# Layer norm of all nodes ahead of the neighbour sum: inside its stage, or in a stage of its own

**Profile.** How to read it: one execution, slowest core, us unless ns; L and a number is a source line. 1 busy time by engine, 2 the same in 40 slices (tenths; PEclk the granted TensorE clock), 3 DMA queues, 4 the chain that set the end, 5 groups by cost and what they waited for, 6 DMA issues and landing times. The chain is left out here.

```text
span 1813.4 us, 36020 instructions
## 1 busy us (share of the span) xinstructions
PE 1560.3 (86%) x9584; PEld 1297.9 (72%) x9584; DVE 1149.1 (63%) x3860; ACT 638.9 (35%) x1349; POOL 698.7 (39%) x1336
## 2 busy tenths in 40 slices
PE   5899999999999934999999559989618999999994
PEld 5788888888888823888888426555307888888894
DVE  5457777777777766556655356666685666666652
ACT  2323333333333311322233152222205565555562
POOL 0122232233222112767767304333404555455551
PEclk9899999999999966999999869999859999999997
DMA  6233434433333344333323434555341222222223
GB/s 108 86 120 132 149 139 148 149 131 130 130 130 139 102 160 148 53 50 48 50 49 52 101 106 157 195 195 194 110 191 31 41 35 38 38 35 35 38 37 93
DMA packets 85362, 184.70 MB, mean 102 GB/s; under 512 B 19789, under 2 KB 62539, under 8 KB 81291
## 3 DMA queue, kind: packets, MB, share of 16 engines
q1 hardware_dynamic: 57386, 128.02, 21.4%
q0 software_dynamic: 22656, 31.07, 10.8%
q10 hardware_dynamic: 5280, 25.17, 3.5%
HBM read 132.66 MB, written 54.99 MB: 103 GB/s over the span
## 5 line engine op out<-in xcount | busy, mean ns | idle before, releaser
L1056 PE MATMUL bank<-ffn_w_in_parts,ffn_x_t 128*128 128x512 f32 x1416 | 361.7, 404 | 1.7 <-DVE ffn_w_in_parts L1195 1.6
L1080 PE MATMUL bank<-ffn_w_out_parts,ffn_hidden_t 128*128 128x256 f32 x2124 | 285.2, 288 | 19.6 <-DVE ffn_hidden_t L1185 19.6
L1056 PEld LDWEIGHTS bank<-ffn_w_in_parts,ffn_x_t 128*128 128x128 f32 x1416 | 259.4, 191 | 56.0 <-DVE ffn_w_in_parts L1195 5.1
L1080 PEld LDWEIGHTS bank<-ffn_w_out_parts,ffn_hidden_t 128*128 128x128 f32 x2124 | 263.5, 192 | 25.1 <-issue 16.0
L659 PE MATMUL bank<-support,attn_probs_t 128*128 128x512 f32 x650 | 247.8, 414 | 5.7 <-DVE attn_probs_t L533 5.3
L624 PE MATMUL bank<-h_t,attn_h_tile 128*128 128x512 f32 (+1 forms) x1092 | 248.8, 382 | 3.9 <-POOL attn_h_tile L493 3.9
L624 PEld LDWEIGHTS bank<-h_t,attn_h_tile 128*128 128x128 f32 x1092 | 197.0, 189 | 46.1 <-issue 4.1
L521 ACT CAST attn_probs_t<-bank 128x512 fp32r<-128x512 f32 (+1 forms) x182 | 98.7, 557 | 358.5 <-PE bank L633 358.5
L1020 POOL DMA_INDIRECT x<-ffn_y,ffn_dst x118 | 196.5, 1665 | 54.5 <-issue 54.5
L1122 ACT ACTIVATE ffn_silu_or_gelu<-bank,w_b_in 128x128 f32<-128x128 f32 x472 | 134.6, 368 | 156.0 <-PE bank L1067 156.0
L661 PE MATMUL bank<-support,attn_probs_t 128*128 128x256 f32 x676 | 185.5, 281 | 0.0
(11 more groups left out here) (248 smaller groups left out, 2336.5 us busy)
## 6 DMA issues: line engine op xcount, KB each, us to landing
adj_tile<-in_adj SPq DMA_DIRECT2D x25, 1663.5 KB, 7.4
mask<-attn_mask ACTq DMA_DIRECT2D x26, 832.0 KB, 3.4
nbr_mask<-mask SPq DMA_DIRECT2D x26, 832.0 KB, 5.6
w_w_in<-in_w SPq DMA_DIRECT2D x16, 512.0 KB, 10.1
w_w_in<-in_w_t SPq DMA_DIRECT2D x16, 512.0 KB, 4.1
w_w_out<-in_w SPq DMA_DIRECT2D x1, 4096.0 KB, 20.2
x<-attn_x_out SPq DMA_DIRECT2D x26, 128.0 KB, 1.7
xn<-attn_x_normed SPq DMA_DIRECT2D x26, 128.0 KB, 2.3
```

The source lines that it names most:

```text
L1056: ins = pe.matmul(bank[2 + 2 * slot + b][:, :], XT[:, slot, xp, k, :], WIP[:, wp, k, b * CH:(b + 1) * CH], start=n == 0 and k == 0, stop=n ...
L1080: ins = pe.matmul(bank[7][:, 0:D], HTT[:, hp, k, :], WOP[:, wp, k, :], start=n == 0 and k == 0, stop=n == 2 and k == KH - 1)
```

**Starting point.**

- time, median of 3 runs: 1808.58 us (1804.75 to 1815.38)
- profiled execution, its own time: 1815.38 us
- span of its trace: 1813.4 us
- TensorE matmul busy: 1560.3 us (86%)
- VectorE busy: 1149.1 us (63%)
- ScalarE busy: 638.9 us (35%)
- `neighbours` in the trace: first instruction 1031.70 us
- its product L1380 (matmul): x676, 169.1 us busy, 390 ns each

**Reference program.**

```python
def _layernorm(x, axis=-1, eps=1e-05):
    m = jnp.mean(x, axis=axis, keepdims=True)
    v = jnp.var(x, axis=axis, keepdims=True)
    return (x - m) / jnp.sqrt(v + eps)

def _L1_gnn_ref(x, adj, W, b):
    agg = jnp.matmul(adj, x)
    out = jnp.matmul(agg, W.T) + b
    return jax.nn.relu(out)

x = x + _L0_gnn_ref(_layernorm(x), adj, ...)
x = x + _L0_ffn_ref(_layernorm(x)[None], ...)[0]
x = x + _L1_gnn_ref(_layernorm(x), adj, L1_gnn_W, L1_gnn_b)      # this layer
x = x + _L1_ffn_ref(_layernorm(x)[None], ...)[0]
```

**Modification.** The normalization leaves `neighbours` and becomes a function `normalize`, called just before it, as a stage of its own with a barrier behind it. It works in spans of 8, 8, 6 and 4 tiles. VectorE computes the lower part of span n-1 after the statistics of span n. In `neighbours`, tile 0 is handled by the same steps as every other tile, the loads of the masks come first in SyncE's queue, and the products wait for no part of `XH`.

```diff
+def normalize(nc, a, x, parts):
+    SPAN = [(0, 8), (8, 16), (16, 22), (22, T)]
+    with ExitStack() as ctx:
+        s = Stage(nc, ctx, "comb")
+        X, Y = s.sb("x", [P, T, D]), s.sb("normed", [P, T, D])
...
+            @block.sync
+            def _(sp):
+                for (lo, hi), there in zip(SPAN, loaded):
+                    sp.dma_start(X[:, lo:hi, :], by_tile[:, lo:hi, :]).then_inc(there, 16)
+            @block.vector
+            def _(dve):
...
+                for n, (lo, hi) in enumerate(SPAN):
+                    dve.wait_ge(loaded[n], 16)
+                    for t in range(lo, hi):
+                        dve.bn_stats(ST[:, t, :], X[:, t, :]).then_inc(chain, 1)
+                    link.n += hi - lo
+                    dve.wait_ge(chain, link.n)
+                    row_statistics(dve, link, ST, MV, var_ready, std_ready, lo, hi, n + 1)
+                    dve.scalar_tensor_tensor(SHIFT[:, lo:hi], MV[:, 0, lo:hi], -1.0, MV[:, 1, lo:hi],
+                                             ALU.mult, ALU.mult).then_inc(shift_ready, 1)
+                    if n:
+                        rest(n - 1)
+                rest(len(SPAN) - 1)
+            @block.scalar
+            def _(act):
+                def norm(n):
+                    lo, hi = SPAN[n]
+                    act.wait_ge(shift_ready, n + 1)
+                    for t in range(lo, hi):
+                        act.activation(Y[:, t, :], X[:, t, :], ACT.Identity, bias=SHIFT[:, t:t + 1],
+                                       scale=MV[:, 1, t:t + 1]).then_inc(normed, 1)
+                    act.wait_ge(normed, hi)
+                    act.copy(parts[:, lo:hi, 0, :], Y[:, lo:hi, :]).then_inc(hi_ready, 1)
+                for n, (lo, hi) in enumerate(SPAN):
+                    square_root(act, MV, var_ready, std_ready, lo, hi, n + 1)
+                    norm(n)
@@ neighbours, sync
-                for (g0, gn), there in zip(GS, all_loaded):
-                    sp.dma_start(X[:, g0:g0 + gn, :], by_tile[:, g0:g0 + gn, :]).then_inc(there, 16)
@@ neighbours, tensor
-                    if known(t) and t == 0:
-                        pe.wait_ge(parts_ready, g + 1)
@@ neighbours, scalar
-                for g in range(G):
-                    norm(g)
-                    if g % 2 == 0:
-                        even(0, 0, g, True)
@@ neighbours, vector
-                statistics(0)
-                for g in range(G):
-                    if g + 1 < G:
-                        statistics(g + 1)
-                    lower(g)
-                    if g % 2 == 0:
-                        odd(0, 0, g + 1, True)
...
-                    if very_first:
-                        return
-                    add(t - 1, 1 - slot, first)
+                    if not very_first:
+                        add(t - 1, 1 - slot, first)
                     odd(t, slot, 1, first)
...
@@ build
+                normalize(nc, a, a["x1"], XH)
                 neighbours(nc, a, bank, XH, a["turned"][1][0], LG, w)
```

More of the change, by code:

```diff
@@ L669, in _, with rest @@
                 tiles(pe, T, step)
+def normalize(nc, a, x, parts):
[3 more added lines that the diff above has]
+        X, Y = s.sb("x", [P, T, D]), s.sb("normed", [P, T, D])
+        MV, ST, SHIFT = s.sb("mean_var", [P, 4, T]), s.sb("row_sums", [P, T, 6]), s.sb("shift", [P, T])
+        loaded = [s.sem(f"x_loaded{i}") for i in range(len(SPAN))]
+        chain = s.sem("dve_chain")
+        var_ready, std_ready, shift_ready = s.sem("variance_ready"), s.sem("std_ready"), s.sem("shift_ready")
+        normed, hi_ready = s.sem("normed"), s.sem("hi_ready")
+        by_tile = x[0:NP, :].rearrange("(t p) d -> p t d", p=P)
+        with nc.Block() as block:
+            @block.sync
[4 more added lines that the diff above has]
+            def _(dve):
+                link = Chain(dve, chain)
+                def rest(n):
+                    lo, hi = SPAN[n]
+                    dve.wait_ge(hi_ready, n + 1)
+                    dve.tensor_tensor(parts[:, lo:hi, 1, :], Y[:, lo:hi, :], parts[:, lo:hi, 0, :], ALU.subtract)
+                for n, (lo, hi) in enumerate(SPAN):
[13 more added lines that the diff above has]
+                def norm(n):
+                    lo, hi = SPAN[n]
+                    act.wait_ge(shift_ready, n + 1)
[7 more added lines that the diff above has]
+                    norm(n)
@@ L1312, in neighbours @@
         bf = [bank[i][:, :].bitcast(BF16) for i in range(2)]
[L1314 to L1319, removed]
         with nc.Block() as block:
@@ L1338, in _ @@
                 assert (T - 2) // 2 * 2 == 8 + w.PIECES
-                by_tile = a["x1"][0:NP, :].rearrange("(t p) d -> p t d", p=P)
-                for (g0, gn), there in zip(GS, all_loaded):
-                    sp.dma_start(X[:, g0:g0 + gn, :], by_tile[:, g0:g0 + gn, :]).then_inc(there, 16)
                 tiles(sp, T, step, head=8)
@@ L1444, in flip_out @@
                     act.copy(AGT[:, slot, :, :], bank[4 + slot][:, 0:D].rearrange("p (k n) -> p k n", k=KD)).then_inc(agt_ready, 1)
[L1446 to L1454, removed]
-                for g in range(G):
-                    norm(g)
-                    if g % 2 == 0:
-                        even(0, 0, g, True)
                 def step(t, uses, slot, first, last):
-                    if first and slot == 0:
-                        return
                     for g in range(0, G, 2):
@@ L1541, in step @@
                     odd(t, slot, 3, first)
-                    finish(t - 1, uses - (1 - slot), 1 - slot, first)
+                    if not very_first:
+                        finish(t - 1, uses - (1 - slot), 1 - slot, first)
                     if last:
```

**Estimate beforehand.** All 26 tiles' normalization, a ScalarE-VectorE relay, bounds tile 0. Normalization to 1068, border 1.5, mask 5.9 and tile 0 11.5 us end near 1087 instead of 1077.7: +9.3 us, 1808.6 to 1818 us, range 1811 to 1825.

**Outcome.** The kernel now needs 0.56% more time.

| | before | after |
|---|---|---|
| time, median (range) | 1807.82 us (1804.75 to 1815.38), 6 runs | 1819.13 us (1814.20 to 1821.43), 6 runs |
| ratio to before, 95% interval | | 1.0056 (1.0033 to 1.0080) |
| profiled execution, its own time | 1815.38 us | 1819.35 us |
| span of its trace | 1813.4 us | 1817.8 us |
| TensorE matmul busy | 1560.3 us | 1551.0 us |

The kernel became slower by 0.56%, which on 1808 us is 10.1 us (6 to 14.5). The two profiled executions differ by only 4 us: the one of before was the slowest of its six runs, and reached the changed stage 3.9 us later (1031.70 against 1027.77 us). So the traces are compared by times counted from the start of the stage in each. From there to the end of the trace it is 781.7 us before and 790.0 after, 8.3 us more.

What follows compares the result with a forecast made beforehand.

Steps and rivals of the forecast that it cites:

- its main step: Start of the neighbour sum: mask load, transposes and all tile 0 products come behind the normalization; tile 0 ends 9.3 us later.
- the first load: Start of normalization: the first 8 tiles of x land about 1.1 us earlier than the 7 did, near 1036.5.
- tile 0: After the first mask lands: transposes and 26 products take about 11.5 us, from near 1075.5 to near 1087.
- the rest of the normalization: ScalarE and VectorE work after the first x load: statistics, norms, copies and last subtraction, ending near 1068.
- the border: Stage boundary between normalization and neighbour sum: about 1.5 us.
- the first mask: Its load behind the border: 5.9 us, as the first x load took, so transposes start near 1075.5.
- The clock: TensorE in tile 0: low in the first group, then rising; products 0.43 us low or 0.24 us high.
- everything later only shifts: After tile 0: all later work only shifts, so the time rises 9.3 us, from 1808.6 to 1818.
- The way to no loss: First mask in 3.5 us, clock high at once: tile 0 ends near 1082, time 1813; chance of same 0.36.

**Why the prediction was right.**

The main cause: the border holds the first loads, the first transposes and all of tile 0 back until the normalization is over. The changed kernel spends 19.0 us between the end of the normalization and the end of tile 0, the kernel before 2.9 us; the normalization itself is 6.0 us shorter; the sum is +10.08 us at tile 0, and the time is +0.56% (+10.1 us). Back in one stage, with tile 0 still wholly behind the normalization, tile 0 ended 1.4 us later than before and the time, 1811.4 us, was not told apart from before's (ratio 1.0013, 0.9991 to 1.0034). With the stage split but the first two masks, the weights and the bias loaded ahead of the border, 6.4 of the 10.1 us were gone in the trace, and the time was 1814.5 us, ratio 1.0040 (1.0017 to 1.0064), which by itself is not told apart from the changed kernel's.

| from the stage's start, us | normalization ends | tile 0's sum copied | between |
|---|---|---|---|
| before | 43.2 | 46.1 | 2.9 |
| changed | 37.1 | 56.2 | 19.0 |
| changed, first loads ahead of the border | 37.1 | 49.7 | 12.7 |
| changed order, one stage | 38.4 | 47.5 | 9.1 |
| changed, TensorE busy before tile 0 | 36.9 | 53.2 | 16.3 |

The forecast, 1818 us in 1811 to 1825, held (1819.13), and its main step, everything of tile 0 exposed behind the normalization, is what the runs show. That it came so close is in part luck, as errors of its terms cancelled: the first load took 1.2 us and tile 0 1.3 us more than forecast, the rest of the normalization 0.3, the border 0.5 and the first mask 0.8 less. Its terms, point by point:

- That the first 8 tiles of x would land 1.1 us sooner, with no weights or masks beside them, was wrong. They were there 5.97 us after the issue (1027.77 to 1033.74), where the first 7 had taken 5.89. The emptier queues did help: in one stage, with the weights, the bias and the gate weights beside them, the same 8 tiles took 7.29 us, against 5.97, 5.90 and 5.75 in three kernels with the stage split. What the forecast left out is that the first piece had grown from 7 tiles to 8, which cost what the queues gave.
- The rest of the normalization was forecast at 31.5 us (1036.5 to 1068) from the old durations and took 31.2 (1033.74 to 1064.91). ScalarE's chain, 0.51 us a tile for the norm and 0.24 for the copy, with 1.5 us of statistics ahead of each later span, set it as said: after the last copy VectorE needs only the 1.23 us subtraction.
- The border, sized at 1.5 us from another pair of stages, took 1.03 us. The first mask, sized at 5.9 us, took 5.13.
- Tile 0 from its first transposes was forecast at 11.5 us and took 12.8 (1071.07 to 1083.90). Most of that is the wait for the bias: TensorE waits for weights and bias behind its first seven transposes, and the bias came 7.8 us after its issue, so 2.24 us passed idle. Before, the bias was loaded beside x, and nobody waited for it. With the loads ahead of the border the same tile took 10.3 us. The forecast had moved the mask behind the border and forgotten the other loads that move with it.
- The clock behaved as the forecast took it: low in the first group (0.50, the 1.2 GHz level, products 0.43 us apart), a mean of 0.76 over tile 0, and 1.00 (2.4 GHz) from tile 1 on. With 60 transposes ahead of it, which kept TensorE at work while the mask was on its way, the clock was high before tile 0; the tile ended 3.0 us sooner, 2.4 of them by the clock. The Trainium skill says of this gate, in "TensorE: Matmul & The Clock Gate", section "Part 1: The HAM clock gate", that "the default state is throttled, and activity releases the throttle". The traces agree: 0.50 where the engine had done nothing for 50 us, 1.00 after the added work.
- That everything later only shifts held exactly up to tile 7 (9.89 us at each). From tile 8 on, weights are loaded beside the masks, TensorE has to wait for masks, and the gap between these two executions wanders, to 7.27 us at tile 25. That stretch, tile 7 to tile 25, took 161.4 us before and 162.1 in one stage, and 158.8, 156.8 and 158.2 in the three kernels with the stage split (the changed one, with the first loads ahead of the border, with TensorE kept busy). So in the traces the split kernels win 2.6 to 5.3 us back there, and no run shows why. Whether this is more than chance between executions stays open, with one trace of each. The timed runs do not settle it: +10.1 us with an interval of 6 to 14.5 fits the gap at tile 0 and the one at tile 25, and with the first loads ahead of the border the time was +7.2 us (3.1 to 11.6), nearer to that trace's +3.6 at tile 0 than to its -1.15 at tile 25.
- The way to no loss, a mask in 3.5 us and the clock high at once, did not come: the mask took 5.13 us, the bias held the products until 9.0 us after the border, and the first group was at the low level.

What interleaving was worth is less than the change lost, by one trace of each kernel. Before, tile 0 was hidden but for 2.9 us, and the normalization was stretched to 43.2 us, among others by ScalarE's 3.90 us idle for the first transposes, whose mask was queued behind all of x. In one stage without interleaving, and in the new spans, it was 38.4 us, and tile 0 cost 9.1. So hiding tile 0 gained 1.4 us net, and the separate stage lost the other 8.6. That is a sum of three, up to rounding: 6.4 us lost by loads that waited for the border without need, 3.6 by the border itself, the identity matrix and the transposes made only then, less 1.3 won back by the first load of x, which landed sooner with no weights beside it.

**What to carry to other kernels.**

A barrier between two stages costs little by itself, here 1.03 us; what costs is what it makes serial. List every load, constant and first tile that ran under the old stage's chain, mask and bias alike, and add each at its latency from issue to landing, with the first tile's products at the low clock where the engine sat idle. If a stage must be split, issue the next stage's first loads ahead of the border: that gave back 6.4 of 10.1 us at tile 0 here, in the trace; the timed medians went from 1819.1 to 1814.5 us, with intervals that overlap. Compare two single traces from the start of the changed stage, not by their ends: these two differed by 4 us in all where the medians differed by 11.

**What was not expected of the hardware.**

The first load of x took longer with loads of other tensors beside it: the first 8 tiles (1 MB) took 7.29 us to the first instruction that used them with weights, bias and gate weights loaded beside x, and 5.75 to 5.97 us in the three kernels without them. One tile less (0.9 MB) took 5.89 us with them beside it. And the bias, 128 KB, took 7.8 us from issue to landing, longer than the first mask of 832 KB issued 0.4 us ahead of it on the other queue; in the kernel before it had taken 7.1 us. What holds the small one up, its copying of one row to 128 partitions or the 256 KB of weights ahead of it in its queue, was not tried.
